# One TensorE semaphore per round and a deeper round pipeline in a routed FFN kernel

### What is the reference?

```python
y = einsum('bct,bcd->bdt', x, cond_weights[itok])         # 32 x 32 x 256
xt = y.reshape(1024, 256)
probs = softmax(xt @ w_router);  top_w, top_i = top_k(probs, 4);  top_w /= sum(top_w)
cw = zeros(1024, 16) with top_w at top_i
g = silu(einsum('td,edh->teh', xt, we1)) * einsum('td,edh->teh', xt, we3) * cw[:, :, None]
moe_out = einsum('teh,ehd->td', g, we2)
shared = silu(xt @ ws1) * (xt @ ws3) @ ws2
out = x + (shared / 5 + moe_out * 4 / 5).reshape(x.shape)
```

### What was edited?

TensorE keeps one semaphore, `round_done`, and increments it once, with the last matmul of the round. Everybody who waited for one of the four old semaphores now waits for the round in which that work is done. The distances grow: gate and up run two rounds behind the rows' turn (one before), the turn of the gated rows four (three before), the second product five (three before, in the same round as the turn). Turning pair n waits for x_hi or x_lo of pair n-2. VectorE does the merges first in its iteration. There are 29 rounds where there were 27. Pieces of the late shared gate and up products stand behind the increments of the last three rounds. Three small index tiles now lie in `back_i`, so the allocation is smaller.

```diff
--- before.py
+++ after.py
@@ -41,7 +41,7 @@
     ITEMS_UP = 2 * PAIRS
     RESULTS = T * TOP_K
     RING = 3
-    LAG = 3
+    GATE, ROWS, DOWN = 2, 4, 5
     SRING = 4
     WARM = 8
     DIAG_ROUND = 17
@@ -87,9 +87,6 @@
         result = nc.dram_tensor("result", [RESULTS, D], F32).ap()
 
         acc = sb("acc", [P, TT, D])
-        itok_rows = sb("itok_rows", [P, 1], I32)
-        quarter_i = sb("quarter_i", [P, 1], I32)
-        cond_idx = sb("cond_idx", [P, 1], I32)
         early_exp = sb("early_exp", [P, 2])
         y_hi = sb("y_hi", [P, KD, T], F32R)
         y_lo = sb("y_lo", [P, KD, T], F32R)
@@ -124,13 +121,14 @@
         slot_i = sb("slot_i", [P, TT, TOP_K], I32)
         token_i = sb("token_i", [P, TILES], I32)
         back_i = sb("back_i", [P, TILES], I32)
+        itok_rows, quarter_i, cond_idx = (back_i[:, k:k + 1] for k in range(3))
         found = sb("found", [P, 4])
         first_i = sb("first_i", [P, 1], I32)
         first_t = sb("first_t", [P, 1])
         about = sb("about", [P, 4])
         below = sb("below", [P, ITEMS_UP])
         valid = sb("valid", [P, ITEMS_UP])
-        item_e_i = sb("item_e_i", [1, PAIRS + LAG - 1, 4], I32)
+        item_e_i = sb("item_e_i", [1, PAIRS + DOWN - GATE, 4], I32)
         item_t_i = sb("item_t_i", [1, ITEMS_UP], I32)
 
 
@@ -252,15 +250,12 @@
         xt_out = sem("xt_out")
         xt_in = [sem(f"xt_in{r}") for r in range(RING)]
         t_cleared = sem("t_cleared")
-        t_turned = sem("t_turned")
+        round_done = sem("round_done")
         t_x_hi = sem("t_x_hi")
         t_x_lo = sem("t_x_lo")
-        t_gate_up = sem("t_gate_up")
         t_silu = sem("t_silu")
         t_g = sem("t_g")
-        t_g_turned = sem("t_g_turned")
         t_g_out = sem("t_g_out")
-        t_down = sem("t_down")
         t_zero = sem("t_zero")
         t_merged = sem("t_merged")
         result_out = [sem(f"result_out{r}") for r in range(SRING)]
@@ -318,6 +313,20 @@
         def halves(n):
             return 1 if ITEMS % 2 and n == PAIRS - 1 else 2
 
+
+
+        def turned(n):
+            return n + 1
+
+        def gate_upped(n):
+            return n + GATE + 1
+
+        def g_turned(n):
+            return n + ROWS + 1
+
+        def multiplied(n):
+            return n + DOWN + 1
+
         def block_in(engine, q):
             r = slice(q * C, (q + 1) * C)
             engine.dma_start(cond_bd[r, :, r], cond_blocks[q]).then_inc(cond_in, 16)
@@ -339,7 +348,7 @@
                     sources = [w.rearrange("e (p k) h -> e p k h", k=KD)[n - FRONT] for w in (we1, we3)]
 
                 if n >= UNITS - 2:
-                    sp.wait_ge(t_gate_up, PLAIN)
+                    sp.wait_ge(round_done, gate_upped(PLAIN - 1))
                     sp.wait_ge(dve_lo, turn[n - (UNITS - 2) + FRONT] + 1)
                 for m in range(2):
                     dst = raw_at[n].rearrange("p (m k h) -> p m k h", m=2, k=KD)[:, m, :, :]
@@ -373,7 +382,7 @@
                     sp.load(values, item_t_i[0:1, some[0]:some[-1] + 1])
                     registers.update({j: sp.snap(v, donate=True, min_val=0, max_val=TILES - 1) for j, v in zip(some, values)})
                 if n >= RING:
-                    sp.wait_ge(t_turned, n - RING + 1)
+                    sp.wait_ge(round_done, turned(n - RING))
                 else:
                     sp.wait_ge(dve_lo, n + 1)
                 for i in range(halves(n)):
@@ -440,7 +449,7 @@
                     pool.wait_ge(items_out, 1)
 
                 if j >= LEAD + 2:
-                    pool.wait_ge(t_turned, (j - LEAD) // 2)
+                    pool.wait_ge(round_done, turned((j - LEAD) // 2 - 1))
                 pool.indirect_dma_start(
                     xs[:, j, :], None, y_of, bass.IndirectOffsetOnAxis(ap=token_i[:, j:j + 1], axis=0),
                 ).then_inc(tile_in[j % TT], 16)
@@ -469,7 +478,7 @@
             def high(n):
                 act.wait_ge(w_in[n], 32)
                 if n >= UNITS:
-                    act.wait_ge(t_gate_up, FREED[n - UNITS] // 2 + 1)
+                    act.wait_ge(round_done, gate_upped(FREED[n - UNITS] // 2))
                 elif n >= E:
                     act.wait_ge(down_done, 2 * (n - E + 1))
                 act.activation(high_of(n), raw_at[n], ACT.Copy).then_inc(act_hi, 1)
@@ -535,22 +544,22 @@
                     act.activation(xt[:, n, j % 2, :], xs[:, bass.ds(tiles[j], 1), :].rearrange("p a d -> p (a d)"), ACT.Copy).then_inc(xt_out, 1)
             for n in HI_BEHIND[-1]:
                 high(n)
-            for i in range(PAIRS + LAG):
+            for i in range(PAIRS + ROWS):
                 if i == 0:
                     act.wait_ge(g_done, STEPS)
                 if i == 1:
                     act.wait_ge(down_done, STEPS)
-                if (n := pair_at(i, LAG)) is not None:
+                if (n := pair_at(i, ROWS)) is not None:
                     b, m = n % 2, halves(n)
-                    act.wait_ge(t_g_turned, n + 1)
+                    act.wait_ge(round_done, g_turned(n))
                     act.activation(gt[:, b, 0:m, :], gt_ps[b][:, 0:m, :], ACT.Copy).then_inc(t_g_out, 1)
                 if (n := pair_at(i, 0)) is not None:
                     b, m = n % 2, halves(n)
-                    act.wait_ge(t_turned, n + 1)
+                    act.wait_ge(round_done, turned(n))
                     act.activation((x_hi[:, b, :, :] if n >= PLAIN else x_f[b])[:, 0:m, :], xt_ps[b][:, 0:m, :], ACT.Copy).then_inc(t_x_hi, 1)
-                if (n := pair_at(i, 1)) is not None:
+                if (n := pair_at(i, GATE)) is not None:
                     b, m = n % 2, halves(n)
-                    act.wait_ge(t_gate_up, n + 1)
+                    act.wait_ge(round_done, gate_upped(n))
                     act.activation(t_sil[:, b, 0:m, :], gu_ps[b][:, 0:m, 0:H], ACT.Silu).then_inc(t_silu, 1)
                 for n in HI_BEHIND.get(i, []):
                     high(n)
@@ -719,7 +728,7 @@
             pair_e = item_ps[0:1, 0, :].rearrange("p (n i) -> p n i", i=2)
             dve.tensor_copy(item_t_i[:, :], item_ps[0:1, 1, :]).then_inc(items_done, 1)
             dve.tensor_copy(item_e_i[:, 0:PAIRS, 0:2], pair_e).then_inc(items_done, 1)
-            dve.tensor_copy(item_e_i[:, LAG - 1:PAIRS + LAG - 1, 2:4], pair_e).then_inc(items_done, 1)
+            dve.tensor_copy(item_e_i[:, DOWN - GATE:PAIRS + DOWN - GATE, 2:4], pair_e).then_inc(items_done, 1)
             chain(dve.tensor_scalar(below[:, :], item_ps[:, 3, :], part[:, 0:1], None, ALU.is_gt))
             dve.scalar_tensor_tensor(out=valid[:, :], in0=item_ps[:, 2, :], scalar=part[:, 0:1], in1=below[:, :],
                                      op0=ALU.is_le, op1=ALU.mult).then_inc(items_done, 1)
@@ -750,35 +759,10 @@
                     add_half(h, j)
 
             tiles = []
-            for i in range(PAIRS + LAG):
-                if (n := pair_at(i, 0)) is not None and n >= PLAIN:
-                    b, m = n % 2, halves(n)
-                    dve.wait_ge(t_x_hi, n + 1)
-                    dve.tensor_tensor(x_lo[:, b, 0:m, :], xt_ps[b][:, 0:m, :], x_hi[:, b, 0:m, :].bitcast(F32),
-                                      ALU.subtract).then_inc(t_x_lo, 1)
-                if (n := pair_at(i, 1)) is not None:
-                    b, m = n % 2, halves(n)
-                    dve.wait_ge(t_silu, n + 1)
-                    dve.tensor_tensor(t_gated[:, b, 0:m, :], t_sil[:, b, 0:m, :], gu_ps[b][:, 0:m, H:2 * H], ALU.mult).then_inc(t_g, 1)
-                if i < 2:
-                    add_shared(i, STEPS // 2 * (i + 1))
-                for n in SPLIT.get(i, []):
-                    low(n)
-                if i == 10:
-                    weights()
-                if ZEROED <= i < TILES // 2:
-
-                    dve.wait_ge(t_turned, i + 1)
-                    dve.memset(merged[:, 2 * i:2 * i + 2, :], 0.0).then_inc(t_cleared, 1)
-                if i % 6 == 1 and (first := 2 * (i - 1)) < ITEMS_UP:
-
-                    registers = [dve.alloc_register(f"merge{first + n}") for n in range(12)]
-                    dve.wait_ge(items_done, 4)
-                    dve.load(registers, item_t_i[0:1, first:first + 12])
-                    tiles += [dve.snap(r, donate=True, min_val=0, max_val=TILES - 1) for r in registers]
-                if (n := pair_at(i, LAG)) is not None:
-
-                    dve.wait_ge(t_down, n + 1)
+            for i in range(PAIRS + DOWN):
+                if (n := pair_at(i, DOWN)) is not None:
+
+                    dve.wait_ge(round_done, multiplied(n))
                     for h in range(halves(n)):
                         it = 2 * n + h
                         if it < 2 * ZEROED:
@@ -790,6 +774,31 @@
                         into = merged[:, bass.ds(tiles[it], 1), :].rearrange("p a d -> p (a d)")
                         dve.scalar_tensor_tensor(out=into, in0=out_ps[n % 2][:, h, :], scalar=valid[:, it:it + 1], in1=into,
```

(67 more changed lines are left out.)

### What did one profiled run look like?

How to read it: one execution, slowest core, us unless ns; L and a number is a source line. 1 busy time by engine, 2 the same in 40 slices (tenths; PEclk the granted TensorE clock), 3 DMA queues, 4 the chain that set the end, 5 groups by cost and what they waited for, 6 DMA issues and landing times.

```text
span 170.4 us, 2807 instructions
## 1 busy us (share of the span) xinstructions
PE 141.8 (83%) x816; PEld 117.8 (69%) x816; DVE 101.7 (60%) x271; ACT 67.4 (40%) x158; POOL 66.5 (39%) x79
## 2 busy tenths in 40 slices
PE   6979999898679499995996896859977999699940
PEld 2449988686467379993995794849866867588730
DVE  1306759989089665647982856727283642415993
ACT  3006349993453242326423425229332311149300
POOL 0600000027747484464563671745366377200000
PEclk9999879999999969999999999999999999999995
DMA  2627889898354634665765542433342022199533
GB/s 67 225 50 191 252 254 342 266 296 282 102 177 127 185 123 154 188 197 180 212 180 166 185 154 92 157 132 140 134 153 94 38 116 95 63 347 417 220 123 123
DMA packets 23742, 29.81 MB, mean 175 GB/s; under 512 B 4113, under 2 KB 20497, under 8 KB 23601
## 3 DMA queue, kind: packets, MB, share of 16 engines
q1 hardware_dynamic: 19632, 19.86, 34.8%
q0 software_dynamic: 3120, 8.52, 15.2%
q10 hardware_dynamic: 976, 1.26, 2.3%
HBM read 17.58 MB, written 6.42 MB: 141 GB/s over the span
## 4 chain that ended last, share of the span: by engine, by line
PE 35%; DVE 17%; another core or an unknown queue 12%; ACT 10%; issue 9%; DMA 9%; POOL 5%; DVEq 1%; ACTq 0%; POOLq 0%; SPq 0%
PE up_ps L997 9%; PE down_ps L1013 5%; PE up_ps L991 5%; POOL result L451 5%; PE gate_ps L950 3%; PE down_ps L912 2%; ACT x_hi L550 2%; DMA raw<-result 2%; PE down_ps L854 2%; DVE acc L809 2%; PE down_ps L975 2%; DMA itok_rows<-in_itok_B 2%; ACT sil L554 2%; ACT gt L546 2%
## 5 line engine op out<-in xcount | busy, mean ns | idle before, releaser
L444 POOL DMA_INDIRECT store_t<-y_of,token_i x32 | 32.5, 1015 | 50.2 <-DVE token_i L709 29.8
L451 POOL DMA_INDIRECT result<-store_t,back_i x32 | 31.1, 971 | 25.6 <-DVE store_t L791 18.2
L1013 PE MATMUL down_ps<-w,gt 128*128 x94 | 25.5, 392 | 10.8 <-issue 6.6
L791 DVE SCALAR_TENSOR_TENSOR store_t<-down_ps,valid,store_t 128x256 f32 x47 | 21.4, 454 | 12.7 <-PE down_ps L1013 3.5
L997 PE MATMUL up_ps<-w_hi,x_hi 128*128 x78 | 23.7, 304 | 3.3 <-DVE x_lo L757 2.7
L1013 PEld LDWEIGHTS down_ps<-w,gt 128*128 128x128 f32 x94 | 16.1, 189 | 14.5 <-issue 13.1
L554 ACT ACTIVATE sil<-up_ps 128x256 f32<-128x256 f32 (+1 forms) x24 | 9.2, 382 | 32.5 <-PE up_ps L997 12.3
L997 PE MATMUL up_ps<-w_hi,x_lo 128*128 x78 | 22.0, 282 | 0.0
L997 PE MATMUL up_ps<-w_lo,x_hi 128*128 x78 | 22.0, 281 | 0.0
L762 DVE TENSOR_TENSOR g<-sil,up_ps 128x256 f32<-128x256 f32 (+1 forms) x24 | 9.8, 410 | 16.9 <-ACT sil L554 15.2
L546 ACT ACTIVATE gt<-down_ps 128x256 f32<-128x256 f32 (+1 forms) x24 | 9.0, 377 | 24.5 <-PE down_ps L975 13.7
(11 more groups left out here) (153 smaller groups left out, 245.2 us busy)
## 6 DMA issues: line engine op xcount, KB each, us to landing
xt<-store_t SPq DMA_DIRECT2D x43, 128.0 KB
raw<-in_L_ffn_we SPq DMA_DIRECT2D x30, 128.0 KB, 3.4
w<-in_L_ffn_we SPq DMA_DIRECT2D x4, 512.0 KB
raw<-result SPq DMA_DIRECT2D x4, 512.0 KB, 4.9
w_lo<-result SPq DMA_DIRECT2D x4, 512.0 KB, 8.1
acc<-in_x SPq DMA_DIRECT2D x2, 512.0 KB, 5.0
y_of<-store_t ACTq DMA_DIRECT2D x1, 1024.0 KB, 6.1
out<-acc SPq DMA_DIRECT2D x3, 256.0 KB, 2.1
```

What stands on the lines that cost most here:

```text
L444: pool.indirect_dma_start(xs[:, j, :], None, y_of, bass.IndirectOffsetOnAxis(ap=token_i[:, j:j + 1], axis=0),).then_inc(tile_in[j % TT], 16)
L451: pool.indirect_dma_start(result, bass.IndirectOffsetOnAxis(ap=back_i[:, j:j + 1], axis=0), merged[:, j, :], None,).then_inc(result_out[j ...
L791: dve.scalar_tensor_tensor(out=into, in0=out_ps[n % 2][:, h, :], scalar=valid[:, it:it + 1], in1=into, op0=ALU.mult, op1=ALU.add).then_inc ...
L1013: last = pe.matmul(out_ps[b][:, h, :], gt[:, b, h, :], w2_of(experts[2 + h]), start=True, stop=True)
```

### How fast was the old version?

| | before |
|---|---|
| median of 3 runs | 172.43 us (171.2 to 174.81) |
| the profiled execution | 172.43 us, span 170.4 us |
| TensorE matmul busy | 141.8 us, 83% |
| VectorE / ScalarE / GpSimd busy | 101.7 / 67.4 / 66.5 us |
| mean granted TensorE clock | 0.969 |
| chain that ended last | PE 35%, DVE 17%, another core or an unknown queue 12%, ACT 10%, issue 9%, DMA 9% |

### What happened to the run time?

Faster: a run takes 1.8% less time than it did.

| | before | after |
|---|---|---|
| median us, 12 runs each | 173.22 (171.2 to 174.92) | 170.21 (168.32 to 173.36) |
| profiled execution, us (span) | 172.43 (170.4) | 170.86 (168.9) |
| TensorE idle, turn of pair 1 to last second product | 14.3 us | 7.3 us |

The ratio is 0.982 (95% interval 0.977 to 0.987): the change makes the kernel 1.8% faster, about 3.0 us, where 5.9 us were forecast. The ratio leaves out runs that are over 1.5% slower than the fastest of their kernel. The traced execution after lies 0.65 us above its median, and the one before 0.8 us under its own, so the two traces differ by only 1.5 us.

What follows compares the result with a forecast made beforehand. TensorE was taken to bound the routed rounds. Idle of 7 us and 1.5 us of late last merge won back, less 3 us of cost, were netted at about 5.9 us: 172.4 to 166.5 us, range 162 to 172 (8 of 10).

Steps and rivals of the forecast that it cites:

- What bounds the rounds: Routed rounds: TensorE is the bound, about 2.95 us a round undisturbed; its increments arrive late now and then, helpers not slow.
- the two turns that the forecast named: Two successive pairs' turns in the routed rounds, at 68.84 and 71.87 us, given as an undisturbed round of about 2.95 us.
- The idle given back: TensorE's waits in the rounds: of 13 us of idle, the change takes 7 back.
- the last merge 1.5 us sooner: End of the rounds: the late last merge gives back 1.5 of its 3.3 us.
- The cost of the change, 3 us: Two more drain hand-offs, and x_lo, silu and gathers released only at round end, cost 3 us.
- The sum: Whole kernel: 7 us of idle and 1.5 of last merge, less 3 of cost, net about 5.9 us.
- The strongest way to the other side: Gathers wait for round n-4's end; if arrivals stay late, eleven rounds stretch 0.6 us, drain adds 3: 176 us; slower 0.11.

### Why was the forecast too high?

- **What bounds the rounds: right.** The forecast said that TensorE bounds them at 2.95 us a round and that its idle comes from its own increments arriving late, not from slow helpers. With GpSimd's indirect transfers replaced by plain ones of SyncE's queue, the old kernel's rounds took 2.95 us each (the two turns that the forecast named lie 3.03 us apart), TensorE was idle for 0.2 us in all of them, and none of its increments was over 0.02 us late.

- **The main cause, which the forecast did not have.** It took the four increments a round to be what arrives late, and fewer of them to be the cure. The number of increments is not what makes them late; GpSimd is. While it issues indirect transfers back to back, TensorE's increments are held, and they are released mostly 0.9 to 1.6 us after a row of issues ends. With those transfers replaced, none of 134 increments (four a round) and none of 67 (one a round) was late, against at least 46 and 18 with them, and the kernels took 149.4 and 153.5 us instead of 173.2 and 170.2. Eight more scatters put into a stage where all increments had been punctual made five of them 1.8 to 9.2 us late, and the kernel took 179.1 us (one run). So the change could hide some of the delay but not remove it. The Trainium skill, TensorE: Matmul & The Clock Gate, section "The cost: per-tile semaphore tail", says that increments on completion serialize, at 26.3 ns each. By that price three fewer a round would save 1.8 us over 23 rounds, an estimate from the page; no run here shows it, and the lateness here, up to 5,300 ns for one increment, is another effect.

- **The idle given back: more than forecast.** 7 of 13 us were to come back, against a cost of 3 us for a longer drain and for releases only at the end of a round. Between the turn of pair 1 and the last second product TensorE's idle fell from 14.3 to 7.3 us and that stretch from 91.7 to 84.8 us (85.8 in a second trace of the same rounds). That is net: the 7.3 us already hold 1.6 us of new waits for `xt`.

- **That fewer increments would come on time, and the last merge 1.5 us sooner: wrong.** The last merge gates the last scatter, the reads back and the tail. In the old kernel it began 3.3 us after its matmul's end. In the changed kernel it began 5.4 us after it in one trace and 3.3 in the other: 2.1 us lost or nothing, and nothing gained in either. That increment was still held, by 5.3 us in the first of them. With the scatters replaced by plain transfers the merge followed its matmul after 0.3 us (old) and 0.4 us (changed).

- **The cost of the change, 3 us: too small.** With nothing held, the deeper pipeline took 4.1 us more than the old one (153.5 against 149.4 us). From the turn of pair 1 to the last second product it took 77.2 against 72.3 us, of which 3.5 us are more idle of TensorE: 1.8 us while the longer pipeline filled and 1.6 us in two waits for `xt`, whose slots and gathers are released at the end of a round instead of behind the turn. In that experiment SyncE's queue carried the gathers and scatters as well, so part of the waits for `xt` belongs to it; the changed kernel itself has three such waits, 1.6 us.

- **The start: no term of the forecast, and 3.2 us in the traces.** The turn of pair 1 began at 53.12 instead of 49.91. TensorE idled 4.0 us before it instead of 2.8, and the matmuls behind the idle ran at half the clock. The wait hangs on one increment of the shared second product. It was 2.4 us late in two traces, both with four increments a round, and 3.8 to 4.0 us late in four, of which one has four increments a round and three have one. Apart from where three small index tiles lie, nothing that the change touches runs ahead of that point, so chance is likely, but six traces do not settle it.

- **The sum.** The forecast set 8.5 us of gain against 3 of cost (and called the net 5.9, where its own terms make 5.5); 3.0 us were measured. By the traces: 6.9 us less in the rounds, 2.1 more before the last merge, 3.2 more at the start, 0.1 more behind, which is 1.5 us less in all; this pair of executions lies closer together than the medians. The change is a trade. If the 4.1 us of cost hold also where increments are held, which no run shows, it gets back about 7 us of waits (3.0 and 4.1, an estimate). With only the scatters replaced, so that increments are held in the first half of the rounds alone, the old kernel took 158.7 us and the changed one 161.1: with half the holding gone the gain was gone as well.

- **What of the gain is due to which part: open.** With the new distances and four increments a round the kernel took 173.9 us (169.4 to 175.8) beside 171.9 us of the old kernel on the same chip (169.8 to 176.2). That shows no gain from the depth alone, and it is too wide to rule one out. Whether one increment a round does better under the same holding is not shown.

- **The strongest way to the other side: a small term.** Gathers and ring slots released a round later were to stretch eleven rounds by 0.6 us. The waits for `xt` came to 1.6 us in all.

### What carries over to other kernels?

Before reworking who signals whom, set the semaphore updates of the trace beside the ends of the instructions that make them: it shows whether helpers are late or the signal is, and what else runs at that time. Count also the updates that are missing from the trace: here 97 and 109 of 418 of VectorE's and ScalarE's were missing with GpSimd's indirect transfers, and none without them. Where TensorE's increments are held by GpSimd's indirect transfers, the transfers are worth far more than the pipeline: here the kernels became 17 us (changed) and about 23 us (old) faster when SyncE's queue moved the same bytes as plain contiguous transfers, against 3 us for hiding the delay. Plain transfers can't follow an index, so that is the price of the holding and not a kernel to be had. A deeper pipeline has a price of its own (4.1 us here), and it should be measured with the delay taken away, so that one knows what it costs once the cause is mended.

### What did the runs show of the hardware?

TensorE's increments were held, and of the other engines' none that was recorded. In the changed kernel one increment of TensorE was recorded 5.3 us after its matmul, while of the 418 increments of VectorE and ScalarE in the same trace 309 were recorded, all within 0.03 us. For the other 109 it is not shown. TensorE goes on with its own matmuls in the meantime. Whether it is GpSimd's issuing or its transfers in flight that hold them was not told apart: the update mostly comes 0.9 to 1.6 us after the last issue of a row has ended, and a scatter's data lands 1.4 us after its issue ends (144.09 plus 0.96 to 146.5). The Trainium skill, Perfetto Trace Analysis, section "Tensor Engine Instruction (MATMUL, LD_WEIGHTS)", says that the recorded end of a matmul is estimated and that the update is pushed once PSUM has acknowledged the writes. The traces agree that recorded end and update may part, but where GpSimd is quiet they lie 0.01 to 0.02 us apart.

At the start the granted clock fell while TensorE was idle. Stretches of the changed kernel (us; busy time of PE, PEld, DVE, ACT, POOL; then the granted clock, DMA share, GB/s):

```profile
46.00:48.00 2.00, 0.00 (x0) 0.00 (x0) 0.00 (x0) 0.39 (x1) 1.00 (x2) 0.85 0.52 144
48.00:50.00 2.00, 0.45 (x1) 0.46 (x2) 1.20 (x2) 0.48 (x1) 0.47 (x1) 0.50 0.48 133
50.00:52.00 2.00, 2.00 (x6) 1.55 (x6) 2.00 (x5) 1.16 (x3) 1.70 (x2) 0.50 0.54 178
52.00:54.00 2.00, 2.00 (x9) 1.62 (x8) 2.00 (x4) 0.00 (x0) 0.17 (x1) 0.50 0.31 92
54.00:56.00 2.00, 2.00 (x12) 1.84 (x11) 2.00 (x4) 1.11 (x2) 1.05 (x1) 0.94 0.19 66
```

In 4.0 us without a matmul (45.6 to 49.6) the granted clock falls, and it is 0.50, that is 1.2 GHz, from 48 to 54 us; the eight shared second products from 49.55 take 3.8 us, where the kernel before needed 1.99 at full clock. So a held increment can cost twice: the wait, and the slow matmuls behind it. It does not always: in the kernel before, 2.8 us of idle ahead of 48.08 left the clock at 1.00, and 2.8 us ahead of 60.00 were followed by 0.50:

```profile
48.00:50.00 2.00, 1.92 (x9) 1.66 (x10) 2.00 (x5) 1.23 (x3) 0.52 (x1) 1.00 0.51 135
62.00:64.00 2.00, 2.00 (x7) 1.71 (x6) 1.03 (x3) 0.87 (x2) 1.43 (x2) 0.50 0.27 94
```
